# Two-layer graph attention: ScalarE evacuates and scales the low halves of a head's sums, in place of GpSimd

**Trace summary.** One profiled execution on the slowest core, in us unless ns is written; L12 is line 12 of the kernel. 1 busy time (PEld: TensorE's weight loads), 2 busy tenths in 40 slices (PEclk: granted clock), 3 DMA queues, 4 the chain that ended last, 5 costly groups with the idle time before them and its releaser, 6 DMA issues. The chain is left out here.

```text
span 2510.6 us, 55957 instructions
## 1 busy us (share of the span) xinstructions
PE 2254.5 (90%) x22198; PEld 2007.5 (80%) x22198; DVE 1965.7 (78%) x3342; ACT 1559.1 (62%) x2906; POOL 1151.4 (46%) x1421
## 2 busy tenths in 40 slices
PE   4998999989999899989999899998999989995775
PEld 3876888878887788878888688887888778884775
DVE  1458788788886888877887878868888678887996
ACT  4006666776665766656666666668666576663664
POOL 2111455615554255533555145561555425551666
PEclk9999999999999999999999999999999999997998
DMA  6661244324443144331453224431444224201010
GB/s 128 91 74 22 37 80 84 51 46 73 73 65 50 35 74 78 58 60 31 73 77 52 60 50 79 79 53 32 72 76 64 51 36 68 55 11 30 31 35 18
DMA packets 196580, 145.12 MB, mean 58 GB/s; under 512 B 142944, under 2 KB 144096, under 8 KB 196320
## 3 DMA queue, kind: packets, MB, share of 16 engines
q1 hardware_dynamic: 177888, 107.98, 17.9%
q0 software_dynamic: 18432, 33.56, 16.1%
HBM read 191.50 MB, written 50.66 MB: 96 GB/s over the span
## 5 line engine op out<-in xcount | busy, mean ns | idle before, releaser
L615 ACT ACTIVATE shared<-Rb,w 128x512 int8<-128x512 f32 x1728 | 1081.7, 714 | 363.3 <-DVE shared L1081 356.0
L799 PE MATMUL accA<-S,shared 128*128 128x257 f32 x4096 | 972.7, 390 | 43.1 <-DVE shared L1009 39.4
L799 PEld LDWEIGHTS accA<-S,shared 128*128 128x128 f32 x4096 | 769.9, 194 | 151.2 <-DVE shared L1009 50.6
L817 PE MATMUL accB<-Sw,shared 128*128 128x130 f16 x7680 | 750.3, 220 | 65.8 <-DVE shared L1085 59.4
L823 PE MATMUL accB<-Sv,shared 128*128 128x130 f16 x7680 | 750.7, 220 | 0.0
L817 PEld LDWEIGHTS accB<-Sw,shared 128*128 128x128 fp8e4 x7680 | 523.0, 98 | 119.7 <-issue 87.8
L1009 DVE SCALAR_TENSOR_TENSOR shared<-Rb,w,mask 128x512 f32<-128x512 f32 x512 | 413.8, 822 | 258.5 <-PE accA L799 243.9
L446 POOL TENSOR_SCALAR shared<-shared 128x520 f32<-128x520 f32 x128 | 224.6, 1755 | 804.7 <-ACT shared L657 796.2
L823 PEld LDWEIGHTS accB<-Sv,shared 128*128 128x128 fp8e4 x7680 | 515.7, 98 | 0.0
L1085 DVE TENSOR_TENSOR shared<-shared,mask 128x512 uint32<-128x512 uint32 x512 | 412.9, 806 | 10.4
L1081 DVE TENSOR_TENSOR shared<-shared,mask 128x512 uint32<-128x512 uint32 x432 | 332.3, 769 | 68.4 <-ACT shared L615 62.9
(11 more groups left out here) (100 smaller groups left out, 1833.8 us busy)
## 6 DMA issues: line engine op xcount, KB each, us to landing
Rb<-R_dram SPq DMA_DIRECT2D x152, 256.0 KB, 3.5
adj_bytes<-in_adj POOLq DMA_DIRECT2D x128, 256.0 KB, 5.3
xb<-in_x SPq DMA_DIRECT2D x32, 512.0 KB, 3.8
out<-xb SPq DMA_DIRECT2D x32, 512.0 KB, 2.8
mask<-adj_bytes SPq DMA_TRANSPOSE x128, 4.3
shared<-in_W SPq DMA_DIRECT2D x2, 256.0 KB, 2.9
R_dram<-R_rows SPq DMA_DIRECT2D x8, 32.0 KB, 1.8
a_cols<-in_a SPq DMA_DIRECT2D x8, 0.2 KB, 11.3
```

Source lines behind the costliest of these rows:

```text
L615: last = nc.scalar.activation(cmp[:, slot, jj // 2, of_pair(jj % 2, 0, CI)], Rb[:, h, :], ACT.Sign, bias=w[1][:, JG * g + jj, h:h + 1], sc ...
L799: last = nc.tensor.matmul(accA[:, k, 0:F + 1], tiles[:, j % RING, k * P:(k + 1) * P], S0[:, j, 0:F + 1], start=j == 0, stop=j == NJ - 1)
L817: nc.tensor.matmul(acc[:, bank, col:col + NP], bits[:, g % BRING, 1, jj // 2, of_pair(jj % 2, k * P, P)], Sw[:, j, h, :, :].rearrange("p a ...
```

**Timings so far.**

| what | value |
|---|---|
| time, median of 3 runs | 2514.3 us (2512.6 to 2515.09) |
| profiled execution, own time and span | 2512.46 us, 2510.6 us |
| busy, TensorE matmul, VectorE, ScalarE, GpSimd | 90%, 78%, 62%, 46% of the span |
| GpSimd's wait for the evacuation, whole program | 796.2 us, 99 times |
| evacuation's wait for GpSimd's last addition (`xb`), all in phase B | 43.6 us, 8 times, longest 9.0 us |
| phase B, 2412 to 2458 us (46.00 us): TensorE, VectorE, ScalarE, GpSimd busy | 34.74, 43.27, 28.67, 30.77 us |
| AB phase, 1450 to 1750 us (300 us): TensorE, VectorE, ScalarE, GpSimd busy | 282.31, 242.54, 202.19, 145.98 us |
| longest idle of VectorE in 2425 to 2475 us, until ScalarE's comparison was there | 1.93 us |

**Task.**

```python
def gat(node_feats, adj, W, b, a):          # layer 1; layer 0 is the same with one head
    f = (einsum('bni,oi->bno', node_feats, W) + b).reshape(B, N, H, c)
    s_src, s_dst = einsum('bnhc,hc->bnh', f, a[:, :c]), einsum('bnhc,hc->bnh', f, a[:, c:])
    logits = leaky_relu(s_src[:, :, None, :] + s_dst[:, None, :, :], 0.2)
    probs = softmax(where(adj[..., None] == 1, logits, -9e15), axis=2)
    return einsum('bijh,bjhc->bihc', probs, f).reshape(B, N, H * c)

x = x + gat0(relu(layernorm(x)), adj, ...)
x = x + gat1(relu(layernorm(x)), adj, ...)
```

**Patch.** The evacuation becomes four ScalarE instructions in place of two: first the high 65 columns of each block, of the first two PSUM banks (six blocks) and then of the third (two blocks), as they are; then the low 65 columns in the same two pieces, multiplied by 1/2048 on the way. GpSimd's `tensor_scalar` that scaled the low halves in SBUF is gone, with the semaphore step behind it; its other seven operations stay. What is computed is the same.

```diff
                         def done(i):
-                            wait_alone(pool, S["b_sum"], 5 * g + (i + 1))
+                            wait_alone(pool, S["b_sum"], 4 * g + (i + 1))
...
                         high, low = num[:, :, 0:CF], num[:, :, CF:NP]
-                        pool.tensor_scalar(low, low, 1 / LOW, None, ALU.mult).then_inc(S["b_sum"], 1)
+                        pool.tensor_tensor(high, high, low, ALU.add).then_inc(S["b_sum"], 1)
                         done(0)
-                        pool.tensor_tensor(high, high, low, ALU.add).then_inc(S["b_sum"], 1)
-                        done(1)
...
                         full = PER_BANK * (BLOCKS // PER_BANK)
-                        nc.scalar.activation(num[:, 0:full, :].rearrange("p (b k) e -> p b (k e)", k=PER_BANK),
-                                             acc[:, 0:BLOCKS // PER_BANK, 0:PER_BANK * NP], ACT.Copy)
-                        nc.scalar.activation(num[:, full:BLOCKS, :].rearrange("p k e -> p (k e)"),
-                                             acc[:, BLOCKS // PER_BANK, 0:(BLOCKS - full) * NP], ACT.Copy)\
-                            .then_inc(S["b_moved"], 1)
+                        for a, factor in enumerate((1.0, 1 / LOW)):
+                            es = slice(CF * a, CF * a + CF)
+                            for banks, blocks, count in ((slice(0, BLOCKS // PER_BANK), slice(0, full), PER_BANK),
+                                                         (slice(BLOCKS // PER_BANK, BLOCKS // PER_BANK + 1),
+                                                          slice(full, BLOCKS), BLOCKS - full)):
+                                last = nc.scalar.activation(
+                                    num[:, blocks, es].rearrange("p (b k) e -> p b k e", k=count),
+                                    acc[:, banks, 0:count * NP].rearrange("p b (k e) -> p b k e", k=count)[:, :, :, es],
+                                    ACT.Copy, scale=factor)
+                        last.then_inc(S["b_moved"], 1)
```

More of the change, by code:

```diff
@@ L452, in steps @@
                             .then_inc(S["b_sum"], 1)
+                        done(1)
+                        pool.tensor_tensor(ns, ns, nn, ALU.add).then_inc(S["b_sum"], 1)
                         done(2)
-                        pool.tensor_tensor(ns, ns, nn, ALU.add).then_inc(S["b_sum"], 1)
+                        pool.tensor_scalar(denB[:, :], ns[:, :, C], TINY, None, ALU.max).then_inc(S["b_sum"], 1)
                         done(3)
-                        pool.tensor_scalar(denB[:, :], ns[:, :, C], TINY, None, ALU.max).then_inc(S["b_sum"], 1)
-                        done(4)
                         pool.tensor_tensor(denB[:, :], denB[:, :], minus_one[:, :], ALU.pow)\
```

**Forecast.** It took TensorE to set the pace in the middle phases (+2 and -2 us) and VectorE to be near its limit in the last; 3 to 5 us at the end plus 3 us within that phase made -7 us: 2507 us, range 2497 to 2515.

**Effect.** The kernel now needs 1.5% less time.

The changed kernel takes 2475.94 us (median of 4 runs, 2473.36 to 2478.47) against 2514.7 us for the kernel before in the same session (2512.6 to 2516.01): 38.8 us less, ratio 0.9847, 95% interval 0.983 to 0.9864. The profiled execution has a span of 2472.0 us.

The account below looks back on a forecast made before the run.

Parts of the forecast that it names:

- the middle phases were put at zero: Seven phases with both layers' sums: TensorE sets the pace, GpSimd has room; +2 us and -2 us were set against each other.
- +2 us for ScalarE's longer evacuation: Middle phases: evacuation must end before TensorE writes accB again, but most start sooner and TensorE has tile work; +2 us.
- -2 us for a less disturbed VectorE: Middle phases: VectorE is less disturbed once the scaling leaves GpSimd's chain; -2 us.
- The longer evacuation was priced at 0.31 us: ScalarE: four pieces estimated at about 1.49 us against 1.18 us for two, so 0.31 us longer per evacuation.
- The feared cost: Rival, middle phases: 112 evacuations each hold TensorE 0.31 us longer, +35 us against -7 us, 2542 us; slower by over 0.2%: 0.11.
- A link of the ring was to lose 1.4 us: Last phase, undisturbed evacuation-chain-evacuation link: 1.53 us scaling plus 0.18 us handover less 0.31 us longer evacuation, 1.4 us saved.
- 3 to 5 us at the end: End of the kernel, where ScalarE waits for GpSimd: the last two or three ring links save 3 to 5 us.
- 3 us within the last phase: Last phase: only 1 us a chunk for VectorE's idle 1.9 us and shorter waits, 3 us in all.
- VectorE as the limit inside the phase: Last phase, one layer left: VectorE, busy 43.27 of 46.00 us per chunk, is close to its limit; only 1 us a chunk.

**Why the prediction was wrong.**

**The main cause.** The gain of 38.8 us is the wide scaling pass leaving GpSimd: with that pass alone removed the kernel took 2475.16 us, the full change 2475.94 us, and with ScalarE's evacuation alone cut into four pieces 2514.46 us against 2513.75 us. It pays in two places. Up to the last chunk of the phases in which both layers run (AB), the program is 25.9 us shorter, of which 22.0 us are 21 chunks that went from 60.02 to 59.01 us (medians): VectorE's operations lose less time beside GpSimd's, and TensorE waits less for them. The rest are 2.7 us around the changes of phase and 1.2 us at the start of the program, before the pass first runs. From there to the end, which is in the main the last phase, it is 12.7 us: there evacuation, GpSimd's chain and the next evacuation form a ring, and the chain is one pass shorter.

**The step that failed: the middle phases were put at zero, because TensorE sets the pace there and GpSimd has room.** The forecast added +2 us for ScalarE's longer evacuation and -2 us for a less disturbed VectorE. TensorE was busy 94% of an AB window, and GpSimd had waited 796.2 us for ScalarE, which looked like slack. But TensorE did stop once a chunk, for VectorE, for 1.8 us and 0.3 us, and these stops shrank to 1.2 us. The 60 us of a chunk are a loop: 27.3 us from VectorE's last wait for TensorE to the end of TensorE's wait for VectorE, in which VectorE idles only 1.0 us, and 32.7 us in which TensorE sets the time. After the change the first part took 26.2 us and the second 32.8 us, so what came off the first part came off the chunk. In the first part four comparisons of VectorE took 3.50 and 2.61 us in one chunk before, and 2.15 and 2.10 us after. Over the program VectorE was busy 24.3 us less with the same instructions. The forecast named the mechanism, a less disturbed VectorE, but gave it 2 us where 22.0 us were measured in these chunks, as it did not ask where in the chunk VectorE is the limit.

**Is it the pass, or when the other passes fall?** Neither alone accounts for all runs. With the pass replaced by an idle of similar length, the chain as long as before, VectorE's stretch was 25.2 us (27.3 before, 26.2 after): a long chain does not lengthen it, VectorE's operations beside GpSimd's wide ones do. With a pass of the same size behind the chain on a tile of its own the stretch was 27.1 us and the kernel took 2515.98 us, so a wide pass costs VectorE in that place too. But with the idle the stretch was 1.1 us shorter than with the change itself, though GpSimd's other passes were the same in both: when they fall counts as well. The timelines divide the gain of the change itself. VectorE's steps in the stretch lost 6.45 us before, of which 0.87 us stood beside the scaling pass and 5.38 us beside GpSimd's other operations; after the change they lost 5.33 us, 5.17 us of it beside the other operations. By this division about 0.9 of the 1.1 us is the pass's own collisions and 0.2 us the shift of the others. It is read from the traces and was not tested by a run of its own. The loss of the kernel with the pass behind the chain is not all collisions either: in 14 of its 21 chunks TensorE's granted clock fell as well, which cost about 1.3 us each, and in the seven others a chunk took 59.9 or 60.0 us.

The Trainium skill, "SBUF — State Buffer", section "SBUF: two separate sides", says that GpSimd and a VectorE operation with two SBUF inputs share a port pair that one of them holds for its whole instruction. The traces agree for GpSimd's 128x520 addition: of 47 VectorE `tensor_tensor` operations of 128x512 that started inside one in the changed kernel, 46 ended after it, and the median was 1.61 us against 0.69 us beside no GpSimd operation. For the scaling pass they differ: in the kernel before, 92 such operations started inside it and took a median of 0.99 us and at most 1.13 us, and 77 of them ended before the pass did, which has a median of 1.69 us. So VectorE was slowed but got through; here the measurement decides.

**The longer evacuation was priced at 0.31 us: too large.** The estimate added up the durations of single instructions. They overlap, and four pieces do so three times where two do so once: before, the second piece starts 0.70 us after the start of the first, which lasts 0.79 us. The whole evacuation went from 1.06 to 1.18 us, 0.12 us more. This belongs to what the Trainium skill, "ScalarE: Activation LUTs", section "What ACT_TABLE_LOAD costs", states: back-to-back ACTIVATEs overlap by about 93 ns; the trace agrees, with 0.09 us here. The feared cost, TensorE held by `accB` in each of 112 evacuations, did not show: with the four pieces alone a chunk took 60.12 us against 60.02 us, and the whole kernel 2514.46 us against 2513.75 us.

**A link of the ring was to lose 1.4 us, in all 3 to 5 us at the end and 3 us within the last phase: right mechanism, half the size.** The last link went from 9.12 to 7.52 us, 1.60 us, a little more than forecast since the evacuation grew less. But the phase gave 12.7 us where 6 to 8 were forecast: from one chunk's last evacuation to the next one's, its second and third chunks went from 46.25 and 46.43 us to 43.26 and 43.28 us, about 3 us each and not 1 us. The forecast took VectorE as the limit inside the phase, at 43.27 of 46.00 us busy; yet in the third chunk VectorE's busy time fell from 43.65 to 42.37 us with the change, and the rest came out of its idle time. Before, VectorE waited 1.9 us for comparisons of ScalarE in each of two chunks; after the change no such wait is over 0.3 us, and VectorE was busy 158.67 of 162 us in this phase. That the ring carries it is shown: with an idle of 1.9 us in the chain the phase took 253.5 us again (253.7 before, 241.0 after), while with a wide pass behind the chain it took 246.4 us. TensorE's granted clock, 0.92 over three of these chunks before and 0.99 after, does not explain it: with the four pieces alone it was 0.95 and the phase took 253.9 us, and in those chunks before no evacuation waited over 0.1 us for TensorE.

**The direction was right, the range was not.** The forecast was 2507 us, 2497 to 2515; missing were the 25.9 us up to the last AB chunk, for which the forecast's sum was zero, and about 6 us of the last phase's 12.7.

**What to carry to other kernels.**

A share of busy time of 94% does not make an engine the limit all through: look for the one or two waits that it has in every round of the loop, and follow what it waits for back to where that engine last waited; time taken off that stretch is taken off each round, as long as no other wait takes its place. Work on GpSimd that looks free can be paid by VectorE: compare the durations of the same VectorE operation with and without a GpSimd pass beside it, and count that as the pass's price before asking whether GpSimd has room. For a row of short ScalarE instructions, read the distance from start to start, not the sum of durations.

**What the hardware showed beyond that.**

- A wait of 2.24 us of TensorE, with the engine busy before it, was followed by a granted clock of 0.50 for some 3 us and about 1.3 us of lost time in the chunk; a wait of 2.2 us in the chunk before left it at 1.00. In that kernel, where every chunk has a wait of about 2.2 us, the clock fell in 14 of 21 chunks; in the kernel before, with waits of 1.8 or 1.9 us, in none of 21. The length of the wait alone does not decide: with the idle in the pass's place, waits of 3.0 us stand in three chunks, and the clock fell in one. What decides stays open here.
- GpSimd's two kinds of wide passes disturb VectorE unequally: a `tensor_tensor` operation of VectorE started inside GpSimd's `tensor_scalar` of 128x520 takes a median of 0.99 us, inside GpSimd's `tensor_tensor` of the same size 1.58 us before and 1.61 us after the change, alone 0.69 us. The length of the pass varied too: the scaling lasted from 1.52 to 2.30 us.
- GpSimd's power of 128x8 numbers took a mean of 1.91 us, longer than the 1.76 us of the scaling of 128x520, yet 63 VectorE `tensor_tensor` operations that started inside it took a median of 0.69 us, as alone: the time of a GpSimd operation does not tell how much it disturbs VectorE.
